# First and last column of a token-shift chunk in one GpSimd copy, first tokens mixed once per span on VectorE, and new durations in the plan

## What was changed

GpSimd now copies columns 0 and 511 of a chunk at once (a source with a stride of 511) into `ends`, one of two small tiles, and subtracts 511 neighbours only; x1c has no column for the token before. The mixes of spans 0 to 6 write tokens 1 to 511. Token 0 of all 8 chunks is mixed in a new function `first`, once per span: five small VectorE operations, which F and R wait for. The last span keeps its own way, with one copy at its edge.

In the plan, durations and latencies have new values: the latency of a result depends on its kind, a change of matmul shape on TensorE costs SWITCH, the ends of scores and probabilities come 0.36 and 0.33 us after their last matmul, a dense product's 0.28 us. `outlet` keeps a dense K or V product of a new sequence back until attention has read the old tile.

```diff
+LATENCY = {"exp": 0.14, "ev": 0.16, "u": 0.15, "eps": 0.15}
+SWITCH = {("W", "S"): 0.15, ("D", "S"): 0.108, ("S", "W"): 0.10, ("S", "D"): 0.096, ("D", "W"): 0.106, ("W", "D"): 0.15}
...
-            self.done[key] = self.dma_free + 1.8
+            self.done[key] = self.dma_free + 1.9
         else:
-            self.done[key] = end + 0.1
+            self.done[key] = end + LATENCY.get(key[0], 0.11)
...
-    copy = {"DVE": 0.70, "ACT": 0.60}
+    copy = {"DVE": 0.70, "ACT": 0.61}
...
-            return [("w", n)] + [("mixk", g, item[2], ch) for ch in range(NCH)]
+            return [("w", n)] + [("mixk", g, item[2], ch) for ch in range(NCH)] + ([("first", g)] if g < LAST else [])
...
-                first = [("lastc0", g)] if g % NSP == 0 else []
-                if ch == 0 and g % NSP == 0:
-                    add(("lastc0", g), {"POOL": 0.15}, [mm], prio=2)
+                first = [("first", g - 1)] if g else []
...
-            add(("diff",) + item[1:], {"POOL": (0.9 if g < LAST else 0.2) + n / 512}, [ev] + sq + first, prio=4 - 2 * late,
+            add(("diff",) + item[1:], {"POOL": 0.25 + n / 500}, [ev] + sq + first, prio=4 - 2 * late,
                 then=lambda: mixes(g, us, ch))
+            if g < LAST and ch == NCH - 1:
+                fm = [("mm", FMM[g - 1]), ("mm", RMM[g - 1])] if g else [("mm", XMM[1]), ("scr", "wv", 0), ("scr", "wv", 1)]
+                add(("first", g), {"DVE": 0.9}, [ev] + fm, prio=3.9)
...
-            add(("exp", k), {"ACT": 0.06 + 2 * n / 1150},
+            add(("exp", k), {"ACT": 0.175 + 2 * n / 1200},
...
-            add(("mask", i), {"DVE": 0.52}, [("exp", 2 * i), ("exp", 2 * i + 1)], prio=0)
+            add(("mask", i), {"DVE": 0.46}, [("exp", 2 * i), ("exp", 2 * i + 1)], prio=0)
...
-        add(("spread", g, t), {"SP": 0.6 * 8}, [("recip", g, t), before(NB, "scale")], mb=0.3)
+        add(("spread", g, t), {"SP": 0.71 * 8}, [("recip", g, t), before(NB, "scale")], mb=0.2)
...
-                us = sum(n / 2400 for *_, n in blocks(i)) + 0.15
+                us = sum(n / 2400 for *_, n in blocks(i)) + SWITCH.get((last, "S"), 0.0)
+                last = "S"
...
-                us = sum(n for *_, n in blocks(i)) / 2400 + 0.11
+                us = sum(n for *_, n in blocks(i)) / 2400 + SWITCH.get((last, "D"), 0.0)
+                last = "D"
...
-        return wait, now
+            ends.append(now + (0.36 if what == "S" else 0.33))
+        return wait, now, last, ends
...
+    def outlet(item):
+
+        what, g = item[:2]
+        if g and g % NSP == 0 and what in "KV":
+            return ("scores", LASTUNIT[g - 1, item[2]]) if what == "K" else ("attended", LASTUNIT[g - 1, NPAIR - 1])
+        return None
...
-        us = HALF * n / SPW if item[0] != "T" else 0.11 * n / 128 + 0.2
-        return max(0.0, r - s.free["PE"]), max(r, s.free["PE"]) + us
+        us = HALF * n / SPW if item[0] != "T" else 0.108 * n / 128
+        to = "W" if item in WIDE or item[0] == "T" else "D"
+        return max(0.0, r - s.free["PE"]), max(r, s.free["PE"]) + us + switch(to), to
...
-                done[key] = end + 0.15 if what == "P" or len(att[at["a"]][1]) == 1 else max(start, end - 0.64) + 0.15
+                done[key] = finished
...
-        done["mm", item] = end + 0.15
+        done["mm", item] = end + 0.28
...
-        x1c = [sb(f"x1c{i}", [128, SPW + 1], F32) for i in range(2)]
-        lastc = sb("lastc", [128, NCH], F32)
+        x1c = [sb(f"x1c{i}", [128, SPW], F32) for i in range(2)]
+        ends = [sb(f"ends{i}", [128, 2 * NCH], F32) for i in range(2)]
+        zero = sb("zero", [128, NCH], F32)
+        step0 = sb("step0", [128, NCH], F32)
+        part0 = sb("part0", [128, 2 * NCH], F32)
...
+                        if g < LAST:
+                            pe.wait_ge(*at["first", g])
...
+                if g < LAST:
+                    n, o = n - 1, o + 1
                 nc.vector.scalar_tensor_tensor(
                     out=dst[:, o:o + n], in0=change, scalar=mu[:, ch:ch + 1], in1=near[:, 0:n],
                     op0=ALU.mult, op1=ALU.add).then_inc(sem["mixed"], 1)
...
+            def first(g):
+
+                here = ends[g % 2][:].rearrange("p (c k) -> p c k", k=2)
+                back = ends[1 - g % 2][:].rearrange("p (c k) -> p c k", k=2)
+                prev = back[:, :, 1] if g % NSP else zero[:]
+                ve.wait_ge(sem["const"], totals["const"])
+                ve.wait_ge(sem["ended"], NCH * g + NCH)
...
+                nc.vector.tensor_tensor(out=step0[:], in0=here[:, :, 0], in1=prev, op=ALU.subtract).then_inc(sem["firsting"], 1)
+                ve.wait_ge(sem["firsting"], firsting[0] + 1)
+                for k, mu in enumerate((muks, murs)):
+                    nc.vector.tensor_tensor(out=part0[:, NCH * k:NCH * k + NCH], in0=step0[:], in1=mu[:],
+                                            op=ALU.mult).then_inc(sem["firsting"], 1)
+                for k, dst in enumerate((xk, xr)):
+                    ve.wait_ge(sem["firsting"], firsting[0] + 2 + k)
+                    nc.vector.tensor_tensor(out=dst[:].rearrange("p (c w) -> p c w", w=SPW)[:, :, 0],
+                                            in0=part0[:, NCH * k:NCH * k + NCH], in1=prev,
+                                            op=ALU.add).then_inc(sem["firsts"], 1)
+                firsting[0] += 3
...
-                    if carried[0]:
-                        gp.wait_ge(sem["carried"], carried[0])
-                    nc.gpsimd.tensor_copy(out=near[:, 0:1], in_=lastc[:, ch:ch + 1]).then_inc(sem["carried"], 1)
-                    gp.wait_ge(sem["carried"], carried[0] + 1)
-                    nc.gpsimd.tensor_copy(out=lastc[:, ch:ch + 1], in_=near[:, n:n + 1]).then_inc(sem["carried"], 1)
-                    carried[0] += 2
+                    nc.gpsimd.tensor_copy(out=ends[g % 2][:, 2 * ch:2 * ch + 2],
+                                          in_=near[:, 0:n:n - 1]).then_inc(sem["ended"], 1)
+                    nc.gpsimd.tensor_tensor(out=change, in0=near[:, 1:n], in1=near[:, 0:n - 1],
+                                            op=ALU.subtract).then_inc(sem["shifted"], 1)
+                    return
```

More of the change, by code:

```diff
@@ L276, in plan, with switch @@
     HALF = 0.863
-    copy = {"DVE": 0.70, "ACT": 0.60}
+    copy = {"DVE": 0.70, "ACT": 0.61}
+    mode = ["W"]
+    def switch(to):
+        return SWITCH.get((mode[0], to), 0.0)
     lasts = {"T": [], "R": [], "F": []}
@@ L402, in dense_finished @@
                 if us == PARTS[0] and ch == 0:
-                    add(("edge",), {"POOL": 0.25}, old + [("diff", LAST - 1, ALL, NCH - 1)], prio=1)
+                    add(("edge",), {"POOL": 0.65}, old + [("diff", LAST - 1, ALL, NCH - 1)], prio=1)
             lasts["T"].append(item)
             add(ev, {"DVE": 0.2 + n / 1000, "ACT": 0.18 + n / 1200}, [mm] + old, prio=2 - late)
-            add(("diff",) + item[1:], {"POOL": (0.9 if g < LAST else 0.2) + n / 512}, [ev] + sq + first, prio=4 - 2 * late,
+            add(("diff",) + item[1:], {"POOL": 0.25 + n / 500}, [ev] + sq + first, prio=4 - 2 * late,
                 then=lambda: mixes(g, us, ch))
+            if g < LAST and ch == NCH - 1:
+                fm = [("mm", FMM[g - 1]), ("mm", RMM[g - 1])] if g else [("mm", XMM[1]), ("scr", "wv", 0), ("scr", "wv", 1)]
+                add(("first", g), {"DVE": 0.9}, [ev] + fm, prio=3.9)
         elif what == "F":
@@ L517, in att_cost @@
     def att_cost(step):
-        now, wait = s.free["PE"], 0.0
+        now, wait, last, ends = s.free["PE"], 0.0, mode[0], []
         for what, i in step:
@@ L547, in att_cost @@
             now = max(now, r) + us
-        return wait, now
+            ends.append(now + (0.36 if what == "S" else 0.33))
+        return wait, now, last, ends
     def dense_bank(step):
         return min(range(nbanks[0]), key=lambda b: ((when([bank_reader[b]]) or 1e9) if bank_reader[b] else 0.0, (b - turn[0]) % (ND + 4)))
+    def outlet(item):
[3 more added lines that the diff above has]
+        return None
     def dense_cost():
         item = den[at["d"]][1]
+        if outlet(item) and outlet(item) not in done:
+            return None
         half = at["half"]
@@ L594, in pe_take @@
     def pe_take(cand):
-        start, which, (wait, end) = cand
+        start, which, (wait, end, to, *ends) = cand
         s.free["PE"] = end
+        mode[0] = to
         if which == "a":
-            for what, i in att[at["a"]][1]:
+            for (what, i), finished in zip(att[at["a"]][1], ends[0]):
                 step = (what, i)
                 key = ("scores" if what == "S" else "attended", i)
-                done[key] = end + 0.15 if what == "P" or len(att[at["a"]][1]) == 1 else max(start, end - 0.64) + 0.15
+                done[key] = finished
                 if what == "S":
@@ L673, in signal_of @@
             "mixr": "mixed", "gate": "gated", "resid": "gated", "olast": "olast", "ready": "ready",
```

(45 more changed lines are left out.)

## The program it belongs to

```python
a = softmax(q @ k.T / sqrt(64) + causal_mask) @ v          # 16 heads
x = layernorm(x + a @ Wo.T)
x_prev = concat([zeros, x[:, :-1]], axis=1)                # the token before
xr = mu_r * x + (1 - mu_r) * x_prev
xk = mu_k * x + (1 - mu_k) * x_prev
out = sigmoid(xr @ Wr.T) * (square(relu(xk @ Wk.T)) @ Wv.T)
x = layernorm(x + out)
```

## The kernel as it stood

| what | us |
|---|---|
| time, median of 3 runs (lowest to highest) | 1306.85 (1306.08 to 1309.56) |
| span of the profiled execution, slowest core | 1305.2 |
| spans of the 8 cores | 1298.2 to 1305.2 |
| TensorE busy | 1202.2 (92%) |
| VectorE busy | 847.7 (65%) |
| ScalarE busy | 743.9 (57%) |
| GpSimd busy | 375.0 (29%) |

### Its profile

One profiled execution on the slowest core, in us unless ns is written; L12 is line 12 of the kernel. 1 busy time (PEld: TensorE's weight loads), 2 busy tenths in 40 slices (PEclk: granted clock), 3 DMA queues, 4 the chain that ended last, 5 costly groups with the idle time before them and its releaser, 6 DMA issues.

```text
span 1305.2 us, 44125 instructions; the slowest of 8 cores (1298.2 to 1305.2 us)
## 1 busy us (share of the span) xinstructions
PE 1202.2 (92%) x17636; PEld 575.2 (44%) x17636; DVE 847.7 (65%) x1232; ACT 743.9 (57%) x1019; POOL 375.0 (29%) x477
## 2 busy tenths in 40 slices
PE   5999998889979999999998999799998899879996
PEld 1445443334433444445664455344443344334453
DVE  0015477868766777862656476457877687678896
ACT  1246666667666776764334554567766677467231
POOL 4001215321153011551216311432113502143152
PEclk9999998899988999999999999899998899889998
DMA  9985854753622337235673447252371234642203
GB/s 141 191 253 137 202 112 133 167 178 101 224 76 75 115 120 236 71 107 163 202 233 123 143 157 237 72 168 77 131 222 52 91 113 147 203 162 79 109 26 130
DMA packets 55352, 185.17 MB, mean 142 GB/s; under 512 B 11888, under 2 KB 28144, under 8 KB 39920
## 3 DMA queue, kind: packets, MB, share of 16 engines
q0 software_dynamic: 19152, 117.45, 31.4%
q1 hardware_dynamic: 36000, 64.89, 15.6%
HBM read 157.39 MB, written 31.46 MB: 145 GB/s over the span
## 4 chain that ended last, share of the span: by engine, by line
PE 67%; DMA 9%; ACT 5%; issue 5%; SPq 5%; DVE 4%; POOL 3%; ACTq 0%; DVEq 0%; POOLq 0%
PE DB L842 45%; PE S L917 8%; PE PVb L967 8%; SPq L1355 5%; DMA rb<-rec 5%; ACT P L1047 5%; PE S L842 3%; DMA kact<-xt 2%; DMA x<-x 1%; DMA y<-x 1%; PE DB L951 1%; DVE rec L1109 1%; PE DB L901 1%; DVE x L1171 1%; POOL QO L1303 1%
## 5 line engine op out<-in xcount | busy, mean ns | idle before, releaser
L1047 ACT ACTIVATE P<-S 128x1024 bf16<-128x1024 f32 (+3 forms) x640 | 538.5, 894 | 178.3 <-PE S L917 175.7
L842 PE MATMUL DB<-xT,ring 128*32 128x512 bf16 (+1 forms) x3200 | 216.4, 382 | 14.3 <-DMA xT<-xt 11.3
L917 PE MATMUL S<-QO,Kt 64*128 64x512 bf16 (+3 forms) x1280 | 187.5, 360 | 39.0 <-ACT P L1047 37.8
L967 PE MATMUL PVb<-P,Vt 128*32 128x512 bf16 (+3 forms) x2560 | 184.8, 366 | 11.4 <-DVE u_s L1215 9.4
L1303 POOL TENSOR_TENSOR QO<-u_s,rb 128x512 bf16<-128x512 f32 x63 | 84.0, 1333 | 376.1 <-DMA rb<-rec 344.2
L842 PEld LDWEIGHTS DB<-xT,ring 128*32 128x32 bf16 (+1 forms) x3200 | 109.8, 97 | 96.1 <-issue 24.5
L1239 POOL DMA_DIRECT2D ring<-wscr x88 | 51.4, 584 | 319.5 <-PE DB L842 233.6
L917 PEld LDWEIGHTS S<-QO,Kt 64*128 64x128 bf16 x1280 | 49.3, 94 | 187.9 <-issue 186.9
L1128 DVE TENSOR_TENSOR psum<-psum,P 128x1024 bf16<-128x1024 bf16 x144 | 117.7, 818 | 15.0
L1126 DVE TENSOR_TENSOR psum<-psum,P 128x1024 bf16<-128x1024 bf16 x144 | 105.0, 729 | 32.7 <-ACT P L1047 32.1
L842 PE MATMUL DB<-ring,QO 128*32 128x512 bf16 (+1 forms) x1808 | 112.7, 384 | 7.5 <-DVE x L1147 5.3
(11 more groups left out here) (133 smaller groups left out, 1347.0 us busy)
## 6 DMA issues: line engine op xcount, KB each, us to landing
ring<-wscr POOLq DMA_DIRECT2D x88, 1024.0 KB, 6.3
rb<-rec SPq DMA_DIRECT2D x504, 32.0 KB, 3.1
x<-x SPq DMA_DIRECT2D x28, 512.0 KB, 9.4
y<-x SPq DMA_DIRECT2D x28, 512.0 KB, 6.8
wscr<-ring SPq DMA_DIRECT2D x12, 1024.0 KB, 6.1
xT<-xt POOLq DMA_DIRECT2D x6, 1024.0 KB, 12.3
ring<-wq POOLq DMA_DIRECT2D x8, 256.0 KB, 22.0
ring<-wk POOLq DMA_DIRECT2D x8, 256.0 KB, 22.6
```

The source lines that it names most:

```text
L842: mi = nc.tensor.matmul(out=out[r:r + w], lhsT=lhs[:, r:r + w], rhs=rhs, start=(cch == 0), stop=(cch == NCH - 1))
L917: mi = nc.tensor.matmul(out=S[k % 2][:, 512 * hh:512 * hh + n], lhsT=Kt[r, T * t + 128 * j:T * t + 128 * j + 128], rhs=QO[g % 2][r, SPW * ...
L967: mi = nc.tensor.matmul(out=PVb[r:r + 32, q0:SPW], lhsT=Vt[:, D * j + 128 * t + r:D * j + 128 * t + r + 32], rhs=P[:, o:o + n], start=j == ...
L1047: nc.scalar.activation(out=P[:, p0:p0 + 1024].rearrange("p (h w) -> p h w", w=512)[:, :, 0:n], in_=S[k % 2][:].rearrange("p (h w) -> p h w ...
```

## Forecast, written ahead of the run

The prediction took TensorE to bound the kernel, busy 1202.2 of 1305.2 us. Its terms summed as 1306.85 - 1 + 1 - 9 - 3 + 6 = 1301 us, range 1290 to 1311; chance of faster 0.54.

## Timing with the edit

Run time went up by 3.4%.

The change made the kernel slower: 1352.24 us median (1348.76 to 1364.82) against 1307.49 us, a ratio of 1.0344 with a 95% interval of 1.0306 to 1.0381.

What follows compares the result with a forecast made beforehand.

Steps and rivals of the forecast that it cites:

- about 75 us of idle time between them: TensorE idle time between load phase and last span, claimed as what a new order can win: about 75 us.
- It will therefore put dense products ahead of scores that are not ready: In the plan's order: scores ending 0.33 to 0.36 us late, against 0.15 before, let dense products go first.
- lowers the wait for exponentials by 9 us: TensorE's 37.8 us of scores waiting for exponentials was to fall by a fifth to a third: -9 us.
- New misfits elsewhere give back 6 us: New misfits of the new order, elsewhere than the exponential and bank-copy waits, were to cost +6 us.
- The wait for the copies out of the attention bank: TensorE's 9.4 us of attention waiting for the copy out of its bank was to fall by a third: -3 us.
- -1 and +1 us: Token shift: some 16 us leaving GpSimd counted as -1 us; the five-step VectorE mix in seven spans as +1 us.
- The way to the slower side that was named: First-token mix waits for GpSimd's queued copy; stalled VectorE holds up bank copies and LayerNorm: about 1313 us; slower 0.22.

## Review

### Why the prediction was wrong

It forecast 1301 us (1290 to 1311) and a faster kernel; the kernel took 1352.24 us.

The main cause: the plan's new durations let dense products run ahead of attention, until there were none left to put beside it. At the end of each of the two sequences attention ran alone, for 51.4 us (19 units) and 34.1 us (some 12 units), with TensorE waiting for exponentials at a granted clock of 0.63 and 0.66. Worked out from TensorE's busy time and clock there, some 46 us were lost; the medians differ by 44.7 us. With all new durations kept and only the lead of dense work capped at 0.1 of a span, the kernel took 1308.51 us, a ratio to before of 0.9998 (0.997 to 1.0026). With the old durations and a lead forced to 0.3 of a span it took 1384.1 us (one execution).

- "The load phase and the last span are hardly touched, so about 75 us of idle time between them is what a new order can win" looked only at what idle time there was to win. What the order could lose was not counted: work that hides exponentials is limited, and taking it early moves the idle time to where it runs out.
- "It will therefore put dense products ahead of scores that are not ready" was right, and it is the step after it that failed: that this lowers the wait for exponentials by 9 us. Each overtaking is a loan from the end of the sequence. The wait rose from 37.8 to 57.3 us, and 23.7 us of that lie in the two stretches. Outside them it was 33.6 us: a fall of 4.2 us was there, about half of the 9 us forecast, and the two ends of sequences outweighed it.
- "New misfits elsewhere give back 6 us" was the term for this, too small by some 40 us. The diff had the clue: the added rule that keeps K and V of a new sequence back until attention has read the old tiles is needed only if dense work gets that far ahead. In the kernel before, with the old durations, it never did: in the order that its plan writes, dense work stands level with attention half-way through the fourth span (next dense position minus next attention position 0.00 of a span), while the new plan has it 0.28 ahead.
- The plan itself held a warning that the prediction did not use. `plan()` simulates TensorE up to its last instruction: at 1236.6 us in the plan before, at 1293.5 us in the new one, and at 1253.0 us with the same new durations and the lead capped. The 40.5 us between the last two are near the 43.7 us that the cap was worth on the chip (1352.24 - 1308.51 us).
- The wait for the copies out of the attention bank was to fall by 3 us; it fell from 9.4 to 7.0 us.
- The token shift was judged rightly: nearly no change was forecast for it, -1 and +1 us, and with the old durations the new token shift gave 1308.07 us, a ratio of 1.0015 (0.9993 to 1.0037). The two-column copies took 22.9 us (25 forecast), and 22.6 us left GpSimd (16 forecast). The five small VectorE steps took 10.0 us over seven spans, 1.4 us a span (about 1 forecast).
- The way to the slower side that was named, VectorE stalled 2 to 3 us per span behind GpSimd's copies, did not happen: that wait was 0.5 us, once. The kernel became slower by another way.

More faithful durations were not the trouble by being wrong: an exponential over 128 x 1024 takes 1.02 us in both traces, and the new plan's 1.03 us is nearer to it than the old 0.95 us. But with 0.95 us put back alone, the kernel took 1299.49 us (one execution; before took 1312.47 us beside it). The rule that picks dense work as soon as scores are 0.3 us late had worked because the old numbers seldom let it fire: in the order that the plan before writes, it sends a dense product, or a half of one, ahead of attention that is due 3 times in the first seven spans, in the new order 73 times. With 1.03 us alone among the old durations the kernel took 1315.76 us (one execution), so other new values are needed as well. Which of them count, no run shows. Later ends of scores and products do not seem to be enough: a plan with these and 1.03 us, and all else old, was not run, but the order that it writes has no more than 5 units in a row without a dense product. Why two of the slow experiments came out longer than forecast also stays open: the token shift of before with all new durations (1371.73 us), and the forced lead (1384.1 us).

### What to carry to other kernels

In a program that weaves two streams, filler work is a budget: a rule that spends it at every small wait needs a bound on how far the filler may lead, or the end of the other stream runs bare. Before new durations go into a greedy plan, list the longest stretch of one stream alone in the old and the new order, and compare the plan's own end with and without a bound on the lead; here that stretch, and not the single waits, decided the time. And when a diff adds a guard for a case that could not occur before, ask what in the diff makes it occur.

### What the hardware showed that was not expected

Attention alone is slow even at full clock. TensorE and ScalarE take turns through two score buffers, and a unit of full size took 2.7 us at the full level (1235.02 to 1237.70 us) and 2.9 us at the lower one (588.22 to 591.12 us), against 1.0 us of TensorE's time when woven. So the alternation, not the clock, makes most of the loss of a unit: at the lower level the matmuls took longer, but TensorE waited 0.70 us per unit (0.40 and 0.30) in place of 1.35 us (0.83 and 0.52). ScalarE was not full either: 33.8 us busy in 51.4 us.

The clock fell although TensorE never waited longer than 0.9 us at a time in the first stretch. There it ran at the upper level through the first units, with waits of 0.83 and 0.52 us in each, and then at the lower one, with short returns (the same two score matmuls took 0.39 us at 579.79 us and 0.61 us at 588.22 us): PVb matmuls went from 0.61 to 1.05 us, and the granted clock between 580 and 620 us was 0.57, most of the time at 1.2 GHz. It was back at 1.00 in the next window, when dense products came back. Three windows of after, the last of them with the units of 2.7 us:

```profile
580.00:620.00 40.00, 30.29 (x228) 7.81 (x230) 20.35 (x29) 25.77 (x31) 2.52 (x2) 0.57 0.05 14
620.00:640.00 20.00, 20.00 (x375) 10.82 (x367) 3.02 (x5) 9.26 (x15) 2.65 (x3) 1.00 0.35 120
...
1230.00:1240.00 10.00, 6.27 (x72) 1.77 (x64) 8.14 (x12) 6.97 (x8) 2.38 (x3) 1.00 0.62 225
```

The Trainium skill, "TensorE: Matmul & The Clock Gate", section "What's actually happening", says that the clock has two levels, 1.2 and 2.4 GHz, and follows how busy the engine has lately been; the trace agrees, with matmuls of the same shape at 0.61 and at 1.05 us on either side of the fall.
